# Shared-expert tiles worked in pairs, with the weights as the stationary operand

### What does this kernel compute?

```python
h = _layernorm(x) * (1 + cb) + sb            # 8192 tokens of 256, after an attention layer
shared = (silu(h @ Wg.T) * (h @ Wu.T)) @ Wd.T  # hidden width 512, every token
probs = sigmoid(h @ router.T + bias)           # 8 experts
scores, indices = top_k(probs, 2)              # scores then divided by their sum
routed = sum over the two experts of w_e * (silu(h @ G_e.T) * (h @ U_e.T)) @ D_e.T
x = x + gb * (shared + routed)
```

### What does the change do?

Shared tiles form pairs. In gate and up a 128x128 piece of the weights is now the stationary operand and the 256 token columns of the two tiles move, so 24 products of 256 columns take the place of 12 of 512 for each tile, and the products leave PE already turned: their four transposes and the eviction from that bank go (high and low parts are made from the product tile in SBUF). Step n covers half of the hidden width for both tiles of its pair; up alternates between two banks; downs are done two tiles at a time on every odd step. Rows are turned two steps ahead in place of one. silu_g and prod have one buffer each. The choice of each group is spread over steps everywhere (before, the last two groups made it in one step), it starts one step earlier, and PE's rank counts come after gate and up of the group's even step n = 4(g+1). The last chunk of the output is added before the last two tiles' results. Routed blocks keep their old form.

```diff
+    silu_g, prod = sb("silu_g", [P, I], F32), sb("prod", [P, I], F32)
+    aT_hi, aT_lo = sb("aT_hi", [P, 3, I], F32R), sb("aT_lo", [P, 3, I], F32R)
...
+    def up_home(k):
+        return (u_bank, a_bank)[k % 2]
...
+    def pe_pair_gate_up(pe, m, k, weights, up_free, value, beside=iter(())):
+
+        pe.wait_ge(f.xT_lo_done, m - k % 2 + 2)
+        if m >= 1:
+            pe.wait_ge(f.silu_done, m)
+        flat = lambda t, c: t[:, k // 2 % 2, c, :, :].rearrange("p t n -> p (t n)")
+        for out, hi, lo, done in ((g_bank, *weights[0], f.gate_mm), (up_home(k), *weights[1], f.up_mm)):
+            if done is f.up_mm and value > 0:
+                pe.wait_ge(up_free, value)
+            for i in range(HALF_IC):
+                o = P * (HALF_IC * (k % 2) + i)
+                for c in range(HC):
+                    x_hi, x_lo = flat(xT_hi, c), flat(xT_lo, c)
+                    w_hi, w_lo = hi(c)[:, o:o + P], lo(c)[:, o:o + P]
+                    for n, (w, x) in enumerate(((w_hi, x_hi), (w_hi, x_lo), (w_lo, x_hi))):
+                        mm = pe.matmul(out[:, 2 * P * i:2 * P * i + 2 * P], w, x, start=(c == 0 and n == 0),
+                                       stop=(c == HC - 1 and n == 2))
+                        if i == HALF_IC - 1 and c == HC - 1 and n == 2:
+                            mm.then_inc(done, 1)
+
+                        small = next(beside, None)
+                        if small:
+                            small()
...
+    def pe_pair_down(pe, m, k, third, weights, parts=(0, 1)):
+
+        hi, lo = weights[2]
+        for half in parts:
+            at = third(k - k % 2 + half)
+            for i in range(HALF_IC):
+                c = HALF_IC * half + i
+                o = 2 * P * i + P * (k % 2)
+                mm = product(pe, f.y_bank[m % 2][:, 0:H], aT_hi[:, at, o:o + P], aT_lo[:, at, o:o + P],
+                             hi(c), lo(c), c == 0, c == IC - 1)
+        if parts[-1] == 1:
+            mm.then_inc(f.y_mm, 1)
...
+    def act_pair_products_high(act, m, at):
+        act.wait_ge(f.prod_done, m + 1)
+        act.activation(aT_hi[:, at, :], prod[:], ACT.Copy).then_inc(f.aT_hi_done, 1)
...
+    def dve_pair_products_low(dve, m, at):
+        dve.wait_ge(f.aT_hi_done, m + 1)
+        dve.tensor_tensor(aT_lo[:, at, :], prod[:], aT_hi[:, at, :].bitcast(F32),
+                          ALU.subtract).then_inc(f.aT_lo_done, 1)
...
+    def dve_products(dve, m, up):
         dve.wait_ge(f.silu_done, m + 1)
         dve.wait_ge(f.up_mm, m + 1)
-        dve.tensor_tensor(prod[:, par, :], silu_g[:, par, :], u_bank[:, 0:I], ALU.mult).then_inc(f.prod_done, 1)
-
+        if inside(m - 1, count):
+            dve.wait_ge(f.aT_lo_done, m)
+        dve.tensor_tensor(prod[:], silu_g[:], up[:, 0:I], ALU.mult).then_inc(f.prod_done, 1)
...
             for n in range(ALL):
-                if n >= 2:
-                    down(n - 2, n % 2, shared_weights)
-                if n >= 1:
-                    f.pe_turn_products(pe, n - 1, (n - 1) % 2)
-                if n + 1 < ALL:
-                    turn(n + 1)
-                else:
+                if n + 2 < ALL:
+                    turn(n + 2)
+                elif n + 1 == ALL:
                     turn_block(0, 0)
-                if 1 <= n < STEPS and n % GS == 0:
-                    pe.wait_ge(logit_done, n // GS)
-                f.pe_gate_up(pe, n, n % 2, shared_weights, router(n) if n < STEPS else iter(()))
-                if n < STEPS and n % GS == 1 and 0 < n // GS <= CLOSE:
-                    ranks(n // GS - 1)
-                if n % GS == 0 and n // GS > CLOSE and n <= STEPS:
+                if n % 2 and n >= 3:
+                    down_pair(n - 3)
+                if n + 1 < STEPS:
+                    pe.wait_ge(f.xT_lo_done, n + 2)
+                    if n and (n + 1) % GS == 0:
+                        pe.wait_ge(logit_done, (n + 1) // GS)
+                smalls = chain(router(0), router(1)) if n == 0 else router(n + 1) if n + 1 < STEPS else iter(())
+                f.pe_pair_gate_up(pe, n, n, shared_weights, f.prod_done, n - 1, smalls)
+                if n % GS == 0 and 1 <= n // GS <= GROUPS:
                     ranks(n // GS - 1)
...
             for i in range(LATE):
                 m = L0 + i
-                down(m - 2, m % 2, weights_of(who[1 + i]) if i < 2 else shared_weights)
-                f.pe_turn_products(pe, m - 1, (m - 1) % 2)
-                if i + 1 < LATE:
-                    turn(m + 1)
-                f.pe_gate_up(pe, m, m % 2, shared_weights)
-            last = L0 + LATE - 1
-            down(last - 1, (last - 1) % 2, shared_weights)
-            f.pe_turn_products(pe, last, last % 2)
-            down(last, last % 2, shared_weights)
+                if i < 2:
+                    down_block(NBLK - 2 + i, (NBLK + i) % 2, weights_of(who[1 + i]))
+                if i == 0:
+                    f.pe_turn_products(pe, m - 1, NBLK - 1, (NBLK - 1) % 2)
+                if i + 2 < LATE:
+                    turn(m + 2)
+                if i % 2 and i >= 3:
+                    down_pair(m - 3)
+                if i == 1:
+                    f.pe_pair_gate_up(pe, m, i, shared_weights, f.aT_lo_done, L0)
+                else:
+                    f.pe_pair_gate_up(pe, m, i, shared_weights, f.prod_done, m - 1 if i else m)
+            last = L0 + LATE - 2
+            for k in range(2):
+                pe.wait_ge(f.aT_lo_done, last + k + 1)
+                for m in (last, last + 1):
+                    if k == 0:
+                        bank_free(m)
+                    f.pe_pair_down(pe, m, local(m), third_of(m), shared_weights, (k,))
...
-                g, i = n // GS - 1, n % GS
-                if 0 <= g < CLOSE:
+                g, i = (n - GS + 1) // GS, (n - GS + 1) % GS
+                if 0 <= g < GROUPS - 1:
                     (choose_first, choose_second, scores, place)[i](g)
-                elif CLOSE <= g < GROUPS and i == 0:
+                elif g == GROUPS - 1 and i == 0:
                     choose_first(g)
+                elif g == GROUPS - 1 and i == 1:
                     choose_second(g)
                     scores(g)
-                elif CLOSE <= g < GROUPS and i == 1:
+                elif g == GROUPS - 1 and i == 2:
                     place(g)
...
+            scale(2)
+            shift(2)
+            f.dve_both_low(dve, 1, 1)
...
+                if n + 3 < STEPS:
+                    scale(n + 3)
+                if n >= 3:
+                    gated(n - 3)
+                if n + 3 < STEPS:
+                    shift(n + 3)
+                if n >= 3:
+                    shared_out(n - 3)
+                if n >= 1:
+                    f.dve_pair_products_low(dve, n - 1, third(n - 1))
                 if n + 2 < STEPS:
-                    scale(n + 2)
-                if n >= 2:
-                    gated(n - 2)
-                if n + 2 < STEPS:
-                    shift(n + 2)
-                if n >= 2:
-                    shared_out(n - 2)
-                if n >= 1:
-                    f.dve_products_low(dve, n - 1, (n - 1) % 2)
-                if STEPS <= n + 1 < ALL:
-                    single_low(n + 1 - STEPS)
-                elif n + 1 < STEPS:
-                    f.dve_rows_low(dve, n + 1, (n + 1) % 2)
-                else:
+                    f.dve_both_low(dve, n + 2, n + 2)
+                elif n + 2 < ALL:
+                    single_low(n + 2 - STEPS)
+                elif n + 1 == ALL:
                     rides(0, 0)
                     f.dve_rows_low(dve, ALL, 0)
                 routing(n)
                 if n == STEPS + 1:
                     dve.tensor_copy(free_i[:], base[0:1, GROUPS, :]).then_inc(free_known, 1)
-                f.dve_products(dve, n, n % 2)
-                if n < STEPS and n % GS == GS - 1:
+                f.dve_products(dve, n, f.up_home(n))
+                if n < STEPS and n % GS == GS - 2:
                     add_logits(n // GS)
                 if n == STEPS + 2:
```

More of the change, by code:

```diff
@@ L7 @@
 from contextlib import ExitStack
+from itertools import chain
 import numpy as np
@@ L792, in inside, with gated_blocks @@
     return not isinstance(n, int) or 0 <= n < count
-def gated_blocks(ctx, nc, d, tag, count, H, I, streams=1):
+def gated_blocks(ctx, nc, d, tag, count, H, I):
     HC, IC = H // P, I // P
+    HALF_IC = IC // 2
     f = Namespace()
@@ L818, in gated_blocks, with pair_rows, both_rows, block_rows @@
     f.y_mm, f.y_out = sem("y_mm"), sem("y_out")
-    flat = lambda t, par: t[:, par, :, :].rearrange("p c t -> p (c t)")
-    f.part = part = lambda t, m, par: t[:, par, 0:f.columns_at(m), :].rearrange("p c t -> p (c t)")
-    def pe_turn_rows(pe, m, par, rows, ready, value):
+    of_rows = lambda columns: x_bank[:, 0:P * columns].rearrange("p (c t) -> p c t", t=P)
+    def pair_rows(t, k):
+        return t[:, k // 2 % 2, :, k % 2, :]
+    def both_rows(t, k):
+        first = k // 2 % 2
```

(187 more changed lines are left out.)

72 lines of the change are left out of this document (40 added, 32 removed).

### Where does the old version spend its time?

One profiled execution on the slowest core, in us unless ns is written; L12 is line 12 of the kernel. 1 busy time (PEld: TensorE's weight loads), 2 busy tenths in 40 slices (PEclk: granted clock), 3 DMA queues, 4 the chain that ended last, 5 costly groups with the idle time before them and its releaser, 6 DMA issues.

```text
span 1663.0 us, 35834 instructions
## 1 busy us (share of the span) xinstructions
PE 1632.9 (98%) x10891; PEld 1468.8 (88%) x10892; DVE 1078.1 (65%) x2600; ACT 813.7 (49%) x1595; POOL 616.3 (37%) x685
## 2 busy tenths in 40 slices
PE   8999999999999999999989999999999999999998
PEld 7799999999999997888878888888888888888887
DVE  7777787778778777888774444444444444444688
ACT  5565666656655555555443333333333333334554
POOL 2644346433522101465662333333333333332441
PEclk9999999999999999999999999999999999999999
DMA  3234433344344616122233223133223332111896
GB/s 128 83 114 140 132 129 115 116 140 132 114 140 152 219 49 222 59 94 81 94 113 107 65 89 95 57 116 113 85 80 111 123 109 74 55 53 51 200 253 161
DMA packets 110771, 189.83 MB, mean 114 GB/s; under 512 B 15125, under 2 KB 75157, under 8 KB 110425
## 3 DMA queue, kind: packets, MB, share of 16 engines
q1 hardware_dynamic: 81480, 125.40, 23.1%
q0 software_dynamic: 27808, 61.12, 12.9%
q10 hardware_dynamic: 1392, 2.10, 0.3%
HBM read 106.60 MB, written 81.97 MB: 113 GB/s over the span
## 4 chain that ended last, share of the span: by engine, by line
PE 57%; DVE 4%; ACT 1%; issue 0%; DVEq 0%; ACTq 0%
PE f_bank L845 33%; PE f_bank L31 5%; PE f_bank L33 5%; PE f_bank L32 5%; PE f_bank L835 5%; PE f_bank L827 3%; DVE f_prod L888 1%; DVE f_aT_lo L882 0%; DVE f_xT_lo L877 0%; ACT w_all L1220 0%; ACT more_rows L1220 0%; DVE w_all L1454 0%; DVE Z L1460 0%; DVE w_all L1425 0%; DVE more_rows L1425 0%
## 5 line engine op out<-in xcount | busy, mean ns | idle before, releaser
L845 PE MATMUL f_bank<-w_all,f_xT_hi 128*128 x1080 | 350.6, 405 | 0.1
L888 DVE TENSOR_TENSOR f_prod<-f_silu_g,f_bank 128x512 f32<-128x512 f32 x199 | 136.7, 687 | 205.0 <-PE f_bank L845 204.8
L882 DVE TENSOR_TENSOR f_aT_lo<-f_bank,f_aT_hi 128x512 fp32r<-128x512 f32 x199 | 137.1, 689 | 158.7 <-ACT f_aT_hi L869 158.5
L845 PEld LDWEIGHTS f_bank<-w_all,f_xT_hi 128*128 128x128 f32 x1080 | 193.0, 188 | 37.9 <-issue 1.3
L1269 ACT ACTIVATE more_rows<-f_bank,score 128x256 f32<-128x256 f32 x135 | 63.9, 474 | 328.1 <-PE f_bank L33 326.4
L1180 POOL DMA_DIRECT2D more_rows<-x_rows x135 | 74.6, 552 | 379.3 <-PE f_bank L827 364.0
L845 PE MATMUL f_bank<-w_all,f_xT_lo 128*128 x540 | 212.8, 394 | 0.0
L869 ACT ACTIVATE f_aT_hi<-f_bank 128x512 fp32r<-128x512 f32 x199 | 117.7, 592 | 137.9 <-PE f_bank L835 137.9
L845 PE MATMUL f_bank<-w_shared,f_xT_hi 128*128 128x512 f32 x512 | 181.7, 431 | 0.0
L690 DVE TENSOR_REDUCE bmax<-s_pair 128x1 f32<-128x512 f32 (+1 forms) x192 | 166.4, 867 | 15.1 <-PE s_pair L33 11.8
L403 ACT ACTIVATE pT_hi<-t_pair 128x512 fp32r<-128x512 f32 (+1 forms) x192 | 135.8, 747 | 79.5 <-PE t_pair L549 77.8
(11 more groups left out here) (258 smaller groups left out, 4147.5 us busy)
## 6 DMA issues: line engine op xcount, KB each, us to landing
w_all<-w_parts SPq DMA_DIRECT2D x84, 256.0 KB, 2.6
more_rows<-x_rows POOLq DMA_DIRECT2D x135, 130.0 KB, 2.4
w_parts<-piece_hi SPq DMA_DIRECT2D x27, 512.0 KB, 2.6
w_parts<-piece_raw SPq DMA_DIRECT2D x27, 512.0 KB, 3.5
XS<-in_x SPq DMA_DIRECT2D x32, 256.0 KB, 3.0
XR<-in_x SPq DMA_DIRECT2D x32, 256.0 KB, 2.7
x<-XR SPq DMA_DIRECT2D x32, 256.0 KB, 4.4
Z<-x SPq DMA_DIRECT2D x4, 2048.0 KB, 11.2
```

Source lines behind the costliest of these rows:

```text
L845: mm = pe.matmul(out[:, 0:I], l, w, start=(c == 0 and k == 0), stop=(c == HC - 1 and k == 2))
L882: dve.tensor_tensor(flat(aT_lo, par), a_bank[:, 0:I], flat(aT_hi, par).bitcast(F32), ALU.subtract).then_inc(f.aT_lo_done, 1)
L888: dve.tensor_tensor(prod[:, par, :], silu_g[:, par, :], u_bank[:, 0:I], ALU.mult).then_inc(f.prod_done, 1)
```

### How long did it take before?

| what | value |
|---|---|
| median of 3 runs | 1664.34 us |
| the profiled execution / its span | 1664.58 / 1663.0 us |
| busy PE / PE weight load / DVE / ACT / POOL | 1632.9 / 1468.8 / 1078.1 / 813.7 / 616.3 us |
| granted clock of TensorE, mean | 0.997 |
| gate and up of the first shared tile begin | 631.2 us |
| gate and up of the first routed block begin | 881.1 us |
| one 512-column gate or up product, start to start (746.50 load, 746.73 product, 746.96 next) | 0.23 us |
| the same with a router product behind it (743.55 to 743.89) | 0.34 us |
| choose_second's six instructions in the last group, first start to the next stage's start (837.46 to 839.00) | 1.54 us |
| last group's places known / its sixteen sends and then the first block's load issued on POOL | 846.8 / 873.39 us |
| turn of products of the last four shared tiles begins | 1640.25, 1645.43, 1650.30, 1655.15 us |
| last down's end / DVE's last sum's end | 1658.8 / 1660.5 us |

### Did it help?

The kernel now needs 0.74% more time.

The changed kernel takes 1677.8 us, median of 9 runs (1675.15 to 1681.3), against 1666.09 us, median of 10 runs of the kernel before: ratio 1.0074, 95% interval 1.0064 to 1.0084. It is slower by some 12 us, where PE was given 28 us less to do. The profiled execution took 1677.13 us, with a span of 1675.5 us.

A forecast was written before the change was run, and what follows sets the result against it. The prediction took PE to bound the shared stages; gains of 10 us early, 2 us late and perhaps 0.5 us in the tail made 1664.3 - 12.5 = 1652 us, 8 times in 10 between 1641 and 1661.

The forecast's parts named there:

- removing the turned products: Shared tiles on PE: turning goes, 0.44 us a tile, 17.6 us over 40 early and 10.6 us over 24 late tiles.
- The rank waits: Early shared tiles: PE waits some 1.8 us for DVE's choice in each of 8 groups, 14 us, against 7.6 us before.
- the early net of 10 us gained: Early shared tiles: 17.6 saved on turning, 6.4 lost at ranks, 5.8 saved on turn waits, 7 lost on pairing and start.
- the start: Start of the early shared tiles: turning two steps ahead and pairing add 2.5 us, part of a 7 us cost.
- the handover to the routed blocks: From the last places to the first block's load: POOL's 27 us, given no cost in the sum.
- the way to the other side: Rank waits 3 us a group, POOL's 27 us, late stage losing 0.2 us a step: about 1669 us; slower, chance 0.08.
- Late tiles: Late shared tiles: a pair takes 9.5 us against 9.7, 2 us gained, perhaps 0.5 us more in the tail.
- Routed blocks: Routed blocks between early and late shared tiles: expected to stay as they were, no change in time.

### Why was the prediction wrong?

1652 us were predicted, within 1641 to 1661, and faster; the kernel got slower, to 1677.8 us.

**The main cause.** PE's rank counts were put behind the short even step, which has lost its downs. PE reaches them before DVE has the choice, in every group of four steps: its products wait 16.2 us in 8 groups (2.2 to 2.3 us in six of them, 1.3 us in the first and the last), against 5.1 us in two waits before. Behind four of these waits the granted clock fell to half, 0.3 to 1.4 us after PE had gone on, and the products ran at half speed for 3.4 us. With the ranks moved one step later and nothing else changed, the kernel took 1660.8 us in place of 1677.8, and the kernel before took 1666.9 us beside it. With the ranks where the change put them and PE kept busy in the wait by products that nobody reads, it took 1672.7 us. So the placement of the ranks costs 17 us, about 5 of them by the clock, and it turns a gain into a loss.

**What removing the turned products is worth: right in size.** The forecast was 0.44 us for a tile. 24 products of 256 columns cost what 12 of 512 did (0.118 us against 0.23 us from start to start). With the ranks later, a group of four steps takes 23.7 us against 25.1 us before: 1.4 of the 1.76 us arrive.

**The rank waits: right in length, short in price.** 1.8 us a group, 14 us in all, were forecast by adding DVE's instructions up to the choice; 2.0 us a group, 16.2 us, were measured. The forecast then took off 7.6 us for such waits before and charged 6.4 us. The 7.6 us were those of the weight loads; the products, which set the time, had waited only 5.1 us, so the measured lengths alone make 11.1 us.

**The step that failed: the early net of 10 us gained.** From attention's last product to the first routed block the time went from 260.7 to 271.4 us, 10.7 us lost. Of this miss of 20.7 us the start holds 3.5 us, the handover to the routed blocks about 9, and steps 0 to 32, which gained 1.6 us (205.1 to 203.5), about 8. The sum counted waits as if they cost their own length, and had no term for the clock. Clock times span says that 18.4 us of full-speed time were missing after the change and 5.0 us before; part of that falls into waits and costs nothing. A changed group of 25.4 us grows to 26.9 us when the clock falls in it. This could be read ahead: in the kernel before, the clock fell for 3.4 us behind both of its waits at the ranks (2.7 us, ended at 812.0, and 2.3 us, ended at 839.0 us).

The same at the start: 2.5 us were forecast, 6.0 us measured from attention's last product to step 0's products (11.4 to 17.4 us). Gate and up begin 2.3 us later (9.7 for 7.4 us after attention), the first step carries eight more router products (0.11 us each, 0.9 us), and the clock, 0.76 over 14 us, is the rest: with unread products in the wait ahead of the first pair the clock stayed at 1.00 and the stretch took 14.6 us, 2.8 us less.

The Trainium skill's page "TensorE: Matmul & The Clock Gate", in its section "HAM oscillation — how this bites in real kernels", tells of a like pattern with waits for DMA: a burst of products, a wait, and each next burst begun at the low clock, so that the penalty is paid again at each wait. This case's trace agrees in kind, with 0.50 for 3.4 us behind a wait and 0.94 over the group that met it; but only four of the eight waits had it.

**A second miss: the handover to the routed blocks.** The sum put no cost there and let the turned products gain 3.5 us over its eight tiles; the stretch from step 32 to the first block grew from 44.2 to 50.5 us. POOL sends the last two groups' rows without a gap, 32 sends at 1.27 us, and loads the first block only behind them. Choosing step by step makes the places of the last group but one known one step later. The sends of the last group, whose places were known at 848.2 us, began only at 853.6 us. PE waited 5.7 us for the first block's rows, and the clock was 0.90 over the stretch. With the places of the last group but one a step earlier the wait was 1.8 us and the stretch 45.8 us. POOL's chain stood in the forecast only as the way to the other side, at 1669 us with more rank waits and a slower late stage. One more wait that the kernel before does not have stands in this stretch: a turn of rows waited 4.0 us, to 864.9 us, for a low part that DVE made behind the tables of the blocks. It was still 4.0 us with the earlier places; what it costs was not tried.

**Late tiles: nearly right in the steady part, wrong in sum.** A pair was put at 9.5 us after 9.7 us; it takes 9.6 us. The first late steps are longer instead (26.9 us for the first five, 24.5 before), and the 24 tiles took 113.2 us for 112.1, where 2 us of gain were forecast. The clock fell there too (0.98 over the stretch), but this is not all: in the run with the ranks one step later it was 1.00 there, and the stretch took 112.3 us. What makes the first pairs long was not tried by itself. PE's busy share in the steady part fell from 1.00 to 0.94: what the turns had cost became waits. They are waits of the turns for rows that ACT normalises (4.0 us in 7 waits, over 76 us), while ACT itself waited 16.5 us for DVE's products. That DVE, with 8.4 us of work in a pair, sets this pace is argued and not tried.

**Routed blocks: 2 us not foreseen.** They took 659.1 us after 657.2. The steps between the first and the last kept their length (647.4 us after, 647.5 before); the first takes 6.3 us in place of 4.9 and the last 5.4 in place of 4.8. These two are where shared pairs and blocks meet; what lengthens them was not tried.

### What carries over to other kernels?

When a change takes work off one engine in every second step, look up what it asks of the others at the end of the short step: a request that a long step hid becomes a wait in every round. Here moving it one step later gave 17 us, and the waits that came in its place were small (3.6 us over five groups). Price a wait of PE at more than its length where products at full clock follow it, and read the granted clock of each stretch, as busy time hides it: look first at what the clock does behind the waits that the kernel already has. Before shortening a stage, follow the serial chain of the slowest queue out of it (here POOL's 32 sends): it does not get shorter with PE.

### What did the runs show of the hardware?

Behind waits of PE of 2.2 to 2.3 us, one in each group of 25.4 us, the granted clock fell to half for 3.4 us in some groups and not in others (0.94 over a group, which then took 26.9 us): in four of six as changed, in five of six with the start filled and in five of six with the earlier places. It did not fall in the wait but 0.3 to 1.4 us behind it (as changed). Unread bf16 products of 512 columns laid into the same waits kept it at 1.00 with the group's length unchanged. Removing the drop at the start alone did not help: with the start filled, its clock went from 0.76 to 1.00 over 14 us and 2.8 us were won there, but another group met a drop and the kernel took 1677.2 us against 1677.8. A product of 256 columns with a 128x128 float32 load of its own, twice as many loads as before, cost nothing more that the trace shows: 0.118 us from start to start, for two of them 0.236 against 0.233 us for one of 512.
